# A two-layer transformer kernel: the first batch's routing in two parts, the maxima of layer 1 turned a slot later, more unread products

### What does this kernel compute?

```python
xn = _layernorm(x)                       # layer 0
q, k, v = split(rmsnorm(xn) @ w_qkv)     # 16 heads of 64, windows of 64 tokens, 16 memory keys per head
attn0 = softmax(masked q @ k.T / 8) @ v @ w_out
w = routing_weights(sigmoid(xn @ Wr))    # zone, or the two nearest experts as a fallback; normalized
ffn0 = sum_e w[e] * ((silu(xn @ Wg[e]) * (xn @ Wu[e])) @ Wd[e])
x = x + attn0 + ffn0
xn = _layernorm(x)                       # layer 1
q, k, v = split(xn @ w_qkv1)             # 16 heads of 8, rotary, causal over all 512 tokens
attn1 = softmax(masked q @ k.T / sqrt(8)) @ v @ w_out1
e = argmax(softmax(xn @ Wgate + bg))
ffn1 = (gelu(xn @ W1[e] + b1[e])) @ W2[e] + b2[e]
x = x + attn1 + ffn1
```

### What was edited?

Four things change. In layer 1, the turn of the maxima of groups 1, 2 and 3 stands one slot later, on TensorE, on VectorE and in the order of the banks; group 0 stays. In the first batch, the last three parts of the routing (fallback, choice, scale: 14 small VectorE operations) go from ahead of the loop to behind the reciprocals of the first half, and the moments of the second batch go from ahead of the first half to behind its maxima. The unread products grow from 30 to 52 at the very start and from 30 to 64 before the first batch's maxima are turned. In the last batch they grow from 30 to 60 before layer 1's input is turned, and 10 new ones stand before the gate's product.

```diff
+def maxima_turn(g):
+
+    return maxima_slot(g) + (MAX_TURN if g == 0 else MAX_TURN + 1)
...
-                if slot == maxima_slot(g) + MAX_TURN:
+                if slot == maxima_turn(g):
                     add(b, ("maxT1", g), "maxT1_copied", g + 1)
...
-            unread_products(bank(0, "xT"), 30)
+            unread_products(bank(0, "xT"), 52)
...
-            turn_maxima0(first, claim_first, 0, 30)
+            turn_maxima0(first, claim_first, 0, 64)
...
                 if not more:
-                    unread_products(o, 30)
+                    unread_products(o, 60)
...
                 o = claim("z1")
+                if not more:
+                    unread_products(o, 10)
                 pe.wait_ge(sem["x1T_copied"], up("x1T_copied", 1))
...
             route_nearest(up_first, 1)
-            route_fallback(up_first)
-            route_choose(up_first)
-            route_scale(up_first)
             dve.wait_ge(loads["keep"], 16)
...
-                if more:
-                    moments0(up_next)
                 if b:
+                    if more:
+                        moments0(up_next)
                     add_output(upto(b - 1))
...
+                    if a == 0 and b == 0:
+                        route_fallback(up)
+                        route_choose(up)
+                        route_scale(up)
                     weighted(4 * a)
                     if a == 0:
                         queries16(up, 1, range(HH))
                         maxima0(b, 1)
+                        if b == 0:
+                            moments0(up_next)
```

### What does the profiler show before the change?

One profiled execution on the slowest core, in us unless ns is written; L12 is line 12 of the kernel. 1 busy time (PEld: TensorE's weight loads), 2 busy tenths in 40 slices (PEclk: granted clock), 3 DMA queues, 4 the chain that ended last, 5 costly groups with the idle time before them and its releaser, 6 DMA issues.

```text
span 1140.8 us, 34742 instructions
## 1 busy us (share of the span) xinstructions
PE 1072.9 (94%) x14634; PEld 776.2 (68%) x14690; DVE 798.9 (70%) x1987; ACT 561.3 (49%) x1033; POOL 243.3 (21%) x535
## 2 busy tenths in 40 slices
PE   7799999999999999999999999999989999999887
PEld 6578747777477864778557774677746777477763
DVE  7768776577766785766867678667776677765673
ACT  5434465264643547335563455634466264643235
POOL 3211043110422014120240203411043110412013
PEclk8899999999999999999999999999999999999899
DMA  8000310003100220003010040100400003000120
GB/s 300 21 4 8 94 27 21 4 27 75 25 22 4 75 40 12 22 3 98 18 30 4 2 98 18 31 3 3 99 27 20 4 24 77 17 21 5 67 47 11
DMA packets 34814, 43.01 MB, mean 38 GB/s; under 512 B 3706, under 2 KB 29314, under 8 KB 34626
## 3 DMA queue, kind: packets, MB, share of 16 engines
q1 hardware_dynamic: 34660, 40.79, 13.1%
HBM read 25.57 MB, written 15.20 MB: 36 GB/s over the span
## 4 chain that ended last, share of the span: by engine, by line
PE 75%; DVE 14%; issue 4%; POOL 3%; ACT 3%; DMA 1%; POOLq 0%; DVEq 0%; ACTq 0%
PE banks L574 10%; DVE mx L1610 9%; PE banks L558 8%; PE banks L559 7%; PE banks L560 7%; PE banks L946 7%; PE banks L721 5%; PE banks L930 4%; PE banks L918 3%; PE banks L762 3%; PE banks L790 3%; PE banks L567 3%; POOL big L1224 2%; PE banks L818 2%; PE banks L741 2%
## 5 line engine op out<-in xcount | busy, mean ns | idle before, releaser
L1610 DVE TENSOR_REDUCE mx<-banks 128x1 f32<-128x384 f32 (+3 forms) x352 | 204.0, 632 | 74.0 <-PE banks L918 72.6
L1166 ACT ACTIVATE big<-banks 128x512 f32<-128x512 f32 (+1 forms) x352 | 177.7, 559 | 102.4 <-PE banks L930 100.1
L1243 POOL TENSOR_SCALAR_AFFINE_SELECT big<-big 128x128 f32<-128x128 f32 (+2 forms) x352 | 122.6, 348 | 424.9 <-ACT big L1166 415.0
L996 ACT ACTIVATE big<-banks 128x512 f32<-128x512 f32 x192 | 114.6, 599 | 139.9 <-PE banks L560 126.1
L1224 POOL TENSOR_SCALAR_AFFINE_SELECT big<-big 64x512 f32<-64x512 f32 x96 | 67.1, 699 | 310.1 <-ACT big L1083 299.5
L918 PE MATMUL banks<-KS,QS 96*128 96x384 bf16 (+3 forms) x512 | 117.0, 299 | 4.1 <-DVE mx L1610 1.8
L930 PE MATMUL banks<-QS,KS 98*128 98x256 bf16 (+3 forms) x512 | 114.6, 300 | 2.7 <-DMA QS<-mrows 2.2
L1068 ACT ACTIVATE act<-banks 128x512 f32<-128x512 f32 x64 | 38.5, 601 | 131.8 <-PE banks L560 131.8
L946 PE MATMUL banks<-big 128*32 128x512 f32 (+3 forms) x1024 | 95.5, 445 | 7.6 <-POOL big L1243 7.3
L1140 ACT ACTIVATE act<-banks,small 128x512 f32<-128x512 f32 x64 | 44.0, 688 | 92.5 <-PE banks L560 92.5
L1485 DVE SCALAR_TENSOR_TENSOR x<-banks,rt,x 128x128 f32<-128x128 f32 x256 | 71.9, 343 | 9.8 <-PE banks L721 8.4
(11 more groups left out here) (227 smaller groups left out, 2134.2 us busy)
## 6 DMA issues: line engine op xcount, KB each, us to landing
scratch<-big SPq DMA_DIRECT2D x16, 384.0 KB, 2.8
QS<-scratch SPq DMA_DIRECT2D x32, 192.0 KB, 3.9
KS<-scratch SPq DMA_DIRECT2D x32, 192.0 KB, 4.4
scratch<-big SPq DMA_DIRECT2D x16, 256.0 KB, 2.6
xin<-in_x SPq DMA_DIRECT2D x8, 256.0 KB, 2.8
x<-in_x SPq DMA_DIRECT2D x8, 256.0 KB, 3.1
scratch<-big SPq DMA_DIRECT2D x16, 128.0 KB, 2.2
out<-hn SPq DMA_DIRECT2D x8, 256.0 KB, 2.4
```

Of the source, the lines that this page charges most:

```text
L996: scalar.activation(dst, src, ACT.Copy).then_inc(sem[done], 1)
L1166: scalar.activation(ring[:, m % RING, 0:w * k], bank(b, ("scores1", m))[:, 0:w * k], ACT.Exp)\
L1243: pool.affine_select(out=block_, in_=block_, compare_op=ALU.is_ge, fill=0.0, base=0, pattern=[[0, k], [1, P]], channel_multiplier=-1).then ...
L1610: dve.reduce_max(mx1[:, 0, t, h0:h0 + k], bank(b, ("rough1", slot))[:, 0:w * k].rearrange("p (h k) -> p h k", h=k), AX)\
```

### How long did it take before?

| | |
|---|---|
| median of 3 runs | 1144.82 us |
| profiled execution, its span | 1142.81 us, 1140.8 us |
| TensorE busy (matmul) | 1072.9 us, 94% |
| VectorE busy | 798.9 us, 70% |
| ScalarE busy | 561.3 us, 49% |
| GpSimd busy | 243.3 us, 21% |
| granted TensorE clock, 10 to 20 us, 20 to 28 us, 28 to 36 us | 0.66, 1.00, 0.79 |
| cut of the first probabilities on VectorE (line 1504) | 46.90 to 47.56 us |
| first batch's fallback, choice and scale on VectorE | 41.59 to 45.66 us |
| first product of the rotary stage, last batch (line 559) | at 1068.33 us, 0.63 us |

### Faster or slower?

Faster: a run takes 0.51% less time than it did.

The changed kernel takes 1137.43 us (median of 18 runs, 1133.09 to 1142.66), the kernel before 1142.85 us in its 18 runs (1140.78 to 1150.44). The ratio is 0.9949, 95% interval 0.9932 to 0.9965: 5.8 us faster. A ratio here is the one on record for all runs of both kernels; it is not the quotient of the two medians and can differ from it by 0.001. A gain in us is worked out from the ratio. The profiled execution took 1137.98 us, its span is 1135.9 us against 1140.8.

A forecast was written before the change was run, and what follows sets the result against it. TensorE, busy for 94% of the span, sets the pace. The terms summed to 9.6 us, of which 7.5 was taken because part would come back as waits for banks or rows: 1137.5 us, range 1131 to 1143.5.

The forecast's parts named there:

- The term for it: First batch: routing and moments go behind VectorE's cut of the probabilities; sums start 3.8 us sooner, of which 2.5 us kept.
- The largest term: Layer 1: the later turn of the maxima cuts TensorE's waits in groups 1 and 2; 0.7 us in 8 batches, about 5 us.
- The start's unread products: First batch: 64 unread products for 30 let values end 1.8 us sooner, but the rows of maxima come unchanged; 0.6 us.
- The last batch's unread products: Last batch: filling the 2.1 and 0.8 us waits before the rotary products, which run at 0.63 us, gives about 1.5 us.
- The rival: Layer 1: group 3's turn behind the output's turn, rows 1 us later every batch, TensorE waits; 1149 us, no chance of its own.

### Why was the prediction right in the sum and wrong in its terms?

The time came where it was forecast, 1137.43 us for 1137.5, but two terms missed by more than half and a third was too small; their errors cancelled, and that is luck. So is a part of the match in time: the forecast was a gain of 7.3 us from 1144.82 us, the median of 3 runs; 18 runs put the kernel before at 1142.85 us and the gain at 5.8 us.

**The main cause.** Most of the gain comes from VectorE's order in the first batch. With that order changed alone the kernel took 1137.98 us against 1142.28, ratio 0.9960 (0.9946 to 0.9974): 4.6 of the 5.8 us. Before, TensorE waited 4.1 us for VectorE's cut of the probabilities, which stood behind 14 small routing operations and the next batch's moments. With the order changed it waits 0.84 us there, for GpSimd's masks, as the prediction said. The sum that ends the first batch's layer 0 begins at 97.67, 98.02 and 98.45 us in the three profiles with the new order, and at 102.02, 103.53 and 103.63 us in the three that leave the first batch as it was.

**The term for it was too small: 2.5 us forecast, 4.6 us measured.** The prediction had the small sums start 3.8 us sooner; the step that failed was that part of this would come back, because VectorE does the routing later, before the casts for the next maxima. It didn't: with the order changed alone, VectorE did the routing from 46.4 to 49.4 us and the casts from 50.6 to 53.4 us, and TensorE was busy for all of 44 to 60 us. The wait had a second price that the prediction left out: behind it the first down products took 2.07 us for 8, against 1.16 with the order changed. The granted clock was 0.79 in 44 to 52 us (at its half level, 1.2 GHz, from 49 us on) and 1.00 without the wait. All eight profiles agree on that: in 44 to 56 us the clock is 1.00 in the three without the wait and 0.72 to 0.86 in the five with it. The Trainium skill (TensorE: Matmul & The Clock Gate, Part 1: The HAM clock gate) gives that clock two levels, 2.4 GHz for a busy engine and 1.2 GHz for an idle one. These rows agree: 2.07 against 1.16 us for the same products.

**The largest term failed: the later turn in layer 1, 0.7 us a batch or 5 us forecast, nothing measured.** Alone it gave a ratio of 0.9998 (0.9983 to 1.0012), that is 0.2 us, and the interval ends at 1.9 us faster. Over the first seven batches layer 1 took 515.8, 516.5 and 519.2 us in the three profiles with the later turn and 515.9 to 517.4 us in the five without it. (The term was also loosely summed: 0.5 and 0.4 us were taken as 0.7, and 8 times 0.7 as 5.) The forecast's own observations held: the wait at the turns fell from 17.7 to 8.2 us, and the 2.8 us for the routing's product disappeared. What failed was taking a removed wait for saved time. In group 2 the 0.39 us wait for the bank of the routing's product turned into a 0.35 us wait a few products later, for VectorE's next maximum. In group 3 the 0.70 us wait became 0.43 us at the output's turn, which now stands ahead and waits for ScalarE's copy (3.4 us in all). VectorE also copies the turned maxima later behind their split than before, by 0.6 us in group 1, about 1.4 us in group 2 and 0.36 us in group 3, so the rows start later. Whether TensorE waits more for them is not clear: 3.4 to 4.8 us in the three profiles with the later turn, 1.7 to 3.7 us in the five without. What is left in an undisturbed batch is about 0.27 us (73.62 to 73.35). The waits named in the profile fell by more than that: by 0.6 us in that batch. Outside those waits the batch took 0.30 us longer; why is open.

**The start's unread products: 0.6 us forecast, nothing measured.** The changed kernel without them had a ratio of 0.9951 (0.9934 to 0.9968) against 0.9949 with them. The values do run at full speed (0.39 us a product instead of 0.63) and end 1.1 us sooner (1.8 us forecast), but the scores behind them then wait 0.93 us for the maxima's rows, a wait that the kernel before did not show. The prediction had seen that rows decide. In the profiles the products still bring the small sums behind the cut 0.45 us sooner, but with them TensorE stands still for 0.96 us within these sums (see the last section), and layer 0 ends no sooner.

**The last batch's unread products: 1.5 us forecast, 1.1 us by time (ratio 0.9990, 0.9971 to 1.0010), 1.9 us in the trace.** Filling the 2.1 and 0.8 us waits kept the granted clock at 1.00 where it was 0.50, and the first rotary products at 0.40 us instead of 0.63; so it is in all three profiles with these products, and at 0.63 us in all five without. The stretch that they shorten took 30.90 to 31.75 us with them and 32.9 to 33.8 without. The size is not settled better than that, but the mechanism is as forecast.

**The rival** had group 3's rows 1 us late in every batch and a slower kernel, 1149 us. They are later in every batch, but by 0.36 us: the turn starts 0.50 us behind VectorE's split of the maxima instead of 0.15, as the output's four products now run ahead of it.

**The sum.** The ratios of the three other parts, each measured alone (VectorE's order, the last batch's products, the later turn), multiply to 0.9960 x 0.9990 x 0.9998 = 0.9948; the whole change measured 0.9949. Each is known to 0.0014 to 0.0020, so the agreement is closer than they allow. The prediction's terms added up to 9.6 us, of which it took 7.5; the parts measured alone add up to 5.9.

### What carries over to other kernels?

Ask of a wait what ends it next: a wait in a loop whose engines, banks and transfers all run close to one another moves to the next reader when it is filled, while a wait that stands alone, at the start of the run and behind work that nobody needs yet, is saved in full, with the clock that it cost (here 4.6 us for 3.3 us less waiting). Put work that only a later stage needs behind the work that the bottleneck waits for. When a filler of unread products is tried, look at where it shifts the rest of the instruction stream: beside 52 products at the start, 64 at the next place cost 0.4% where 56 cost nothing.

### What did the hardware show that was not expected?

**Stops in TensorE's instruction stream.** TensorE at times stands still for no engine and no transfer, up to 2.03 us, mostly within long runs of 64-column products. 52 and 64 unread products at the start, with nothing else changed, made the kernel 4.6 us slower (ratio 1.0040, 1.0024 to 1.0055): in the profile a stop of 2.02 us fell on the last 4 of the first batch's 128 sums, right behind a wait of 3.68 us, and the queries behind it started at half speed. With 8 products fewer the slowdown was gone (ratio 0.9998, 0.9983 to 1.0013), and three other stops stood exactly 8 products later in their runs. So their place is bound to the count of instructions ahead. The traces also show what comes just before them. In the eight profiles (the kernel before, the changed one and six variants) TensorE stands still without a releaser for 0.4 us or more 39 times, and each time it goes on 2.3 to 3.0 us after a 16 KB packet of a DMA queue of kind "instruction" starts, which is 1.2 to 1.6 us after that packet ends; a moment picked at random stands so far behind such a packet in 8% of cases. That these stops are waits for loads of code fits all of this. Why about 5 of some 117 packets in a run are late was not tried.

**They also spread the times.** The stretch from layer 1's last reciprocal to the next sum takes 62.10 us ahead of the changed kernel's second batch, undisturbed, and 65.88 us ahead of its third, with a stop of 1.75 us and a mean granted clock of 0.97. Two profiles of kernels that differ by 5 us are therefore better compared stage by stage than by their spans.
